# The last slot of a ring of gathered rows, fetched row by row through SyncE's queue

### What does this kernel compute?

```python
def graph_conv(x, row, col, etype, W):
    N, C = x.shape
    idx = row * N_EDGE_TYPE + etype
    gathered = x[col]
    s = jax.ops.segment_sum(gathered, idx, num_segments=N * N_EDGE_TYPE)
    cnt = jax.ops.segment_sum(jnp.ones((col.shape[0],), x.dtype), idx, num_segments=N * N_EDGE_TYPE)
    col_data = s / jnp.maximum(cnt, 1.0)[:, None]
    return col_data.reshape(N, N_EDGE_TYPE * C) @ W

h = silu(dual_gn(x, batch_id, gn1_w, gn1_b))
h = graph_conv(h, row, col, edge_type, conv1_w)
h = silu(dual_gn(h, batch_id, gn2_w, gn2_b))
h = graph_conv(h, row, col, edge_type, conv2_w)
return h + x
```

### Which lines change?

From the second turn on, slot 31 is no longer gathered by GpSimd. SyncE waits until the chunk that lay there before is multiplied, loads 128 row numbers into registers, 16 at a time, and issues one DMA of 1 KB for each row. TensorE waits for them by a new semaphore. The row numbers of all these chunks are copied once, at the start of the first pass, through DRAM onto one partition (`rows_at`).

```diff
--- before.py
+++ after.py
@@ -835,6 +835,7 @@
 
     hot_ready, added, done, cleared = sem(name + "hot"), sem(name + "added"), sem(name + "done"), sem(name + "cleared")
     arrived, before = S.arrived, round_of_gathers * (CHUNKS // RING) * 16
+    fetched, listed = sem(name + "fetched"), sem(name + "listed")
     with ExitStack() as ctx:
         hot = ctx.enter_context(nc.sbuf_tensor(name + "hots", [P, PAIR, P], FP32))
         rows = ctx.enter_context(nc.sbuf_tensor(name + "rows", [P, RING, CH], FP32))
@@ -844,11 +845,30 @@
             T = TypeWeights(nc, ctx, sem, name + "t_", E, counts)
         banks = [ctx.enter_context(nc.psum_tensor(f"{name}bank{u}", [P, 512], FP32)) for u in range(GRP // 2)]
         with nc.Block() as block:
+            @block.sync
+            def _(sp):
+                regs = [sp.alloc_register(f"{name}row{u}") for u in range(16)]
+                if round_of_gathers == 0:
+                    sp.dma_start(S.row_list.rearrange("i p -> p i"), E.take[:, RING - 1::RING], allow_slow_non_contiguous=True).then_inc(listed, 16)
+                    sp.wait_ge(listed, 16)
+                    sp.dma_start(S.rows_at[0:1, :], S.row_list.rearrange("(a i) p -> a (i p)", a=1)).then_inc(listed, 16)
+                    sp.wait_ge(listed, 32)
+                sp.sem_inc(fetched, 16)
+                for i in range(1, CHUNKS // RING):
+                    sp.wait_ge(done, i * RING + RING)
+                    for p in range(0, P, 16):
+                        sp.load(regs, S.rows_at[0:1, i * P + p:i * P + p + 16])
+                        at = [sp.snap(r, min_val=0, max_val=TYPES * TROWS - 1) for r in regs]
+                        for u in range(16):
+                            sp.dma_start(rows[p + u:p + u + 1, RING - 1, :], table[bass.ds(at[u], 1), :]).then_inc(fetched, 16)
+
             @block.gpsimd
             def _(pool):
                 for c in range(CHUNKS):
                     if c % GRP == 0 and c >= RING:
                         pool.wait_ge(done, c + GRP)
+                    if c % RING == RING - 1 and c >= RING:
+                        continue
                     pool.indirect_dma_start(rows[:, c % RING, :], None, table,
                                             bass.IndirectOffsetOnAxis(ap=E.take[:, c:c + 1], axis=0)).then_inc(arrived[c % RING], 16)
 
@@ -904,7 +924,11 @@
                             T.tensor(pe, S, None, i * 2 + (u // HALF + 2), g, True)
                         pe.wait_ge(hot_ready, i * RING + (u + 1))
                         pe.wait_ge(added, i * RING + (u + 1))
-                        pe.wait_ge(arrived[u], i * 16 + (before + 16))
+                        if u == RING - 1:
+                            pe.wait_ge(arrived[u], 16 * (round_of_gathers + 1))
+                            pe.wait_ge(fetched, i * (16 * P) + 16)
+                        else:
+                            pe.wait_ge(arrived[u], i * 16 + (before + 16))
                         pe.matmul(banks[u % len(banks)][:, 0:CH], hot[:, u % PAIR, :], rows[:, u, :], start=True, stop=True).then_inc(done, 1)
                         if counts and u % G4 == G4 - 1:
                             T.tensor(pe, S, i * 8 + (g + 8), i * 2 + (u // HALF + 2), g, False)
@@ -1775,6 +1799,7 @@
     feature_table = nc.dram_tensor("feature_table", [TYPES * TROWS, CH], FP32).ap()
     node_table = nc.dram_tensor("node_table", [BLOCKS * P, HROW], FP32).ap()
     sorted_codes = nc.dram_tensor("sorted_codes", [P * CHUNKS, 1], INT32).ap()
+    row_list = nc.dram_tensor("row_list", [CHUNKS // RING, P], INT32).ap()
     local_rows = nc.dram_tensor("local_rows", [CHUNKS, P], BF16).ap()
     with ExitStack() as ctx:
         S = Shared()
@@ -1808,6 +1833,7 @@
             S.row_i = keep(conv, "row_i", [P, 1], INT32)
             S.group_i, S.group_of, S.group_row = keep(conv, "group_i", [P, P], INT32), keep(conv, "group_of", [P, 1], INT32), keep(conv, "group_row", [P, 1])
             S.weight = keep(conv, "weight", [P, WIDE])
+            S.row_list, S.rows_at = row_list, keep(conv, "rows_at", [1, CHUNKS // RING * P], INT32)
             S.etype = keep(conv, "etype", [P, CHUNKS])
             counts = keep(conv, "counts", [P, BLOCKS, TYPES])
             with ExitStack() as lists:
```

### What does the profiler show before the change?

The page is one execution under the profiler, slowest core; times in us unless marked ns, Lnnn a source line. Parts: engine busy times, 40 slices in busy tenths (PEclk is TensorE's granted clock), DMA queues, the critical chain, the costliest instruction groups (busy, mean ns, idle before and its releaser), DMA issues. The chain is left out here.

```text
span 3088.2 us, 44663 instructions
## 1 busy us (share of the span) xinstructions
PE 2281.3 (74%) x9522; PEld 1442.7 (47%) x9522; DVE 2200.4 (71%) x6906; ACT 1325.5 (43%) x3162; POOL 1919.9 (62%) x1881
## 2 busy tenths in 40 slices
PE   6999256676668978777873588888883688888870
PEld 3555134443344543333331465566652466665650
DVE  7999168877766758888886366677767367776767
ACT  2676140000004355555553556556531655655621
POOL 1777677777760047777771277777761577777731
PEclk6999667888878999999996767878776677777775
DMA  2333133333343433333332344444440444444431
GB/s 76 95 88 97 28 86 104 105 105 104 105 99 119 151 118 103 104 103 103 103 103 23 110 125 127 123 132 131 133 82 17 140 123 130 129 121 130 122 52 43
DMA packets 158723, 316.02 MB, mean 102 GB/s; under 512 B 35721, under 2 KB 98674, under 8 KB 158578
## 3 DMA queue, kind: packets, MB, share of 16 engines
q0 software_dynamic: 86272, 221.95, 28.2%
q1 hardware_dynamic: 70538, 90.60, 8.6%
q10 hardware_dynamic: 1768, 1.83, 0.2%
HBM read 257.77 MB, written 56.25 MB: 102 GB/s over the span
## 5 line engine op out<-in xcount | busy, mean ns | idle before, releaser
L1448 POOL DMA_INDIRECT g_p_rows<-node_table,by_dst_take x832 | 847.8, 1019 | 433.2 <-issue 245.2
L852 POOL DMA_INDIRECT a_rows<-feature_table,by_src_take x832 | 800.9, 963 | 456.0 <-issue 232.7
L908 PE MATMUL a_bank<-a_rows,a_hots 128*128 128x256 f32 x1664 | 584.6, 455 | 197.3 <-DMA a_rows<-feature_table,by_src_take 110.3
L1652 PE MATMUL g_p_bank<-g_p_rows,g_p_hots 128*128 128x272 f32 x1664 | 658.3, 543 | 58.3 <-DVE g_p_rows L1486 37.3
L1477 DVE TENSOR_TENSOR acc<-acc,g_p_bank 128x272 f32 x832 | 358.6, 431 | 224.8 <-PE g_p_bank L1652 157.2
L908 PEld LDWEIGHTS a_bank<-a_rows,a_hots 128*128 128x128 f32 x1664 | 299.3, 214 | 440.4 <-issue 216.4
L1652 PEld LDWEIGHTS g_p_bank<-g_p_rows,g_p_hots 128*128 128x128 f32 x1664 | 394.4, 257 | 203.0 <-DVE acc L1477 88.1
L626 DVE TENSOR_TENSOR acc<-acc,a_bank 128x256 f32 x832 | 346.5, 416 | 96.3 <-PE a_bank L908 73.9
L603 DVE TENSOR_SCALAR a_hots<-col,by_src_local,weight 128x128 f32<-128x128 f32 x848 | 294.1, 349 | 98.9 <-PE a_bank L908 78.9
L1049 PE MATMUL f_py<-w_sb,f_ht 128*128 128x512 f32 (+1 forms) x800 | 324.6, 549 | 6.8 <-ACT f_ht L1019 6.8
L1012 POOL DMA_INDIRECT sorted_codes<-code_i,dest x200 | 239.4, 1197 | 137.6 <-issue 137.6
(11 more groups left out here) (377 smaller groups left out, 3351.8 us busy)
## 6 DMA issues: line engine op xcount, KB each, us to landing
feature_table<-f_y SPq DMA_DIRECT2D x50, 896.0 KB, 4.3
g_p_lists<-local_rows SPq DMA_DIRECT2D x52, 512.0 KB, 4.0
a_rows<-feature_table,by_src_take POOLq DMA_INDIRECT x832, 2.8
g_p_rows<-node_table,by_dst_take POOLq DMA_INDIRECT x832
node_table<-g_h SPq DMA_DIRECT2D x10, 660.0 KB, 3.4
w_sb<-in_L_gnn_conv_w SPq DMA_DIRECT2D x4, 896.0 KB, 8.7
sorted_codes<-code_i,dest POOLq DMA_INDIRECT x200
out<-x_sb SPq DMA_DIRECT2D x4, 640.0 KB
```

The source lines that it names most:

```text
L852: pool.indirect_dma_start(rows[:, c % RING, :], None, table, bass.IndirectOffsetOnAxis(ap=E.take[:, c:c + 1], axis=0)).then_inc(arrived[c ...
L908: pe.matmul(banks[u % len(banks)][:, 0:CH], hot[:, u % PAIR, :], rows[:, u, :], start=True, stop=True).then_inc(done, 1)
L1448: pool.indirect_dma_start(rows[:, c % SLOTS, 0:HROW], None, node_table, bass.IndirectOffsetOnAxis(ap=E.take[:, c:c + 1], axis=0)).then_inc ...
L1652: pe.matmul(banks[c % BANKS][:, 0:ACCW], hot[:, c % SLOTS, :], rows[:, c % SLOTS, :], start=True, stop=True).then_inc(summed, 1)
```

### What were the times without the change?

| | |
|---|---|
| median of 3 runs | 3085.55 us (3083.38 to 3094.91) |
| profiled execution | 3089.93 us, span 3088.2 us |
| PE, DVE, ACT, POOL busy | 74%, 71%, 43%, 62% of the span |
| gathers of the convolutions (L852, POOL) | 832, 800.9 us busy, mean 963 ns |
| their matmuls (L908, PE) | 1664, 584.6 us busy, mean 455 ns |
| their adds (L626, DVE) | 832, 346.5 us busy, mean 416 ns |
| first gather pass / second | from 391.6 us / to the last gather at 1634.8 us |
| granted TensorE clock, whole span | 0.812 |

### Did it help?

Run time went up by 22.6%.

The changed kernel took 3788.18 us (median of 4 runs, 3781.32 to 3791.27) against 3086.64 us before: a ratio of 1.2265, 95% interval 1.2235 to 1.2294. The profiled execution has a span of 3789.5 us.

A forecast was written before the change was run, and what follows sets the result against it. GpSimd's gathers were taken to set the pace, about 40 us a turn; SyncE's new loop would take 128 x 0.40 + 15 + 3 = 69 us, losing 29 us in each of 24 turns: 3750 us, range 3370 to 4400.

The forecast's parts named there:

- 76% busy in the second pass: Second pass before the change: TensorE and VectorE were taken to be busy for 76 to 85% of it.
- 128 issues at 0.40 us: SyncE's queue, each turn: 128 one-row fetches at 0.31 us plus an estimated 0.09 us each for register addresses.
- 8 loads at 1.92 us, 15 us: SyncE, each turn: 16 register loads before each 16 fetches, priced by VectorE's 1.92 us idle, 15 us in all.
- Landing, 3 us: End of SyncE's loop each turn: landing of the rows adds 2.8 us, the median of a gather, entered as 3.
- Shortened slightly by a faster start after each stall: Across 24 turns: the total loss of about 690 us includes a slight reduction from faster starts after stalls.
- the stated 29 us x 24: Both passes: twenty-four turns each lose 69 - 40.3 = 29 us, about 690 us in all.
- GpSimd's 24 gathers, 30 us: GpSimd's path, both passes: 24 gathers fewer at 1.25 us each take off 30 us, 1.0%.
- The lower end of the range, 3370 us: Whole kernel: the fastest time in the predicted range of 3370 to 4400 us.
- the floor of 3510 us: Whole kernel: 58 us a turn, with nothing charged for the register addresses, gives 3510 us.
- The way to the other side: SyncE's loop hides if issues take under 0.17 us and loads cost little: 3056 us; chance of faster 0.08.

### Why was the prediction right, and the step of it that was not?

**The main cause, shown: SyncE's chain of 128 issues and 8 register loads a turn takes 68.9 us on average, with its landing, where GpSimd's gathers took about 40, and TensorE waits for its end.** The pass can't overtake it, since SyncE may start only when the last chunk of the turn before is multiplied, and the last chunk of this turn needs all 128 rows. With 64 rows instead of 128 the kernel took 3063.2 us, with no fetch at all 3062.53, and with 128 it took 3788.18: nothing is lost until the chain is longer than the turn, and then all that is over. The kernels that fetch all 128 rows bear it out; the turn is the mean of the 24 in each trace, and 38.8 us is that of the kernel without fetches, where 31 gathers of 1.25 us set it:

| SyncE's work in a turn | turn, us | 24 x (turn - 38.8), us | time over the 3062.53 us without fetches |
|---|---|---|---|
| 128 issues from fixed rows, no registers | 40.5 | 41 | 43.5 |
| one register load, addresses kept | 47.1 | 199 | 197.5 |
| one register load, each address worked out | 59.5 | 497 | 498.4 |
| the change: 8 loads, each address worked out | 68.9 | 722 | 725.7 |

**Where the turn was put: right, and in part by luck.** The prediction forecast 69 us a turn and 3750 us in all; measured were 68.9 and 3788. Its terms missed in both directions, and the misses cancel: the issues came out 1.3 us above it, the loads 1.5 us below, the landing 0.4 us below. And it took TensorE to be 76% busy in the second pass before; the window gives 411.69 of 520 us, 79%, and 76% is GpSimd's share, which changes nothing in the sum.

- *128 issues at 0.40 us.* Measured 0.41. The parts were split otherwise: 0.31 was read from small transfers with fixed addresses, and 0.09 added for the register addresses, an estimate that no row stood behind. With fixed rows the kernel took 3106.06 us and its issues stood 0.294 us apart; with addresses that are kept from earlier rows 0.32; with each address worked out, 0.41. So registers cost 0.116 us an issue and not 0.09, of which working out the address is 0.09, and the fixed issue was 0.294 and not 0.31: two small misses that nearly cancel.
- *8 loads at 1.92 us, 15 us.* Measured, with the values taken from them, 8 x 1.7 = 14 us. The 1.92 us had been read off VectorE's idle time at the head of its own loop, which does the same work; here the load itself is 1.23 us, the values taken from it 2 x 0.18. Taking 7 of 8 loads away (the values still taken each time) saved 9.2 us a turn, with 3560.94 us in all.
- *Landing, 3 us.* SyncE waits 2.4 us a turn, from its last issue to the end of the last chunk's matmul.
- *"Shortened slightly by a faster start after each stall": wrong.* After a stall TensorE does run ahead through the chunks that are already there, from slot 0 to slot 30 in 30.7 us where it took 38 before, but then it stands at slot 31 for 35.3 us on average (846.4 us in 24 waits); nothing that happens inside the turn shortens SyncE's chain. This step failed, and leaving it out takes the forecast closer: the stated 29 us x 24 is 696, and 3086 + 696 = 3782.
- *GpSimd's 24 gathers, 30 us.* Measured 24 us, by the kernel that neither gathers nor fetches them (3062.53 against 3086.95). In the change nothing of it shows, since GpSimd waits 632.4 us.
- *The lower end of the range, 3370 us,* lies 140 us under the floor of 3510 us that the sum itself gives, and no term leads to it.

The way to the other side asked for less than 0.17 us an issue and cheap loads. Even with fixed rows and no loads an issue takes 0.294 us: 128 of them are 37.6 us, the turn is 40.5, and the kernel takes 3106.06 us against 3086.95 before.

The Trainium skill, in "Trainium Kernel Development and Optimization", section "Key Constraints", says that DMAs issued from SyncE's, ScalarE's and GpSimd's queues run on the same 16 DMA engines and that several issuers only save the sequencer's issue time. That the queues share the engines no run here shows. With the second half the runs agree: with 24 gathers left out and nothing fetched the kernel is 24 us faster, with 64 rows a turn fetched by SyncE it takes the same 3063 us, and what the change lost is SyncE's time to issue. GpSimd saves 1.25 us a turn, and SyncE spends 66.

The Trainium skill's page "DMA: Bandwidth & Descriptors", section "Anatomy of one DMA — SWDGE (gpsimd) path", puts the sequencer's dispatch of a DMA at about 50 ns. That is for a DMA issued by GpSimd; by that figure 128 issues would be 6.4 us, an estimate, and the fetch would hide. SyncE's rows here show 0.25 us for one with a fixed address and 0.294 us from one to the next, and the measurement decides.

### What carries over to other kernels?

Price a row-by-row fetch by its issues: rows x (issue + address work), plus the register loads, against the time that the buffer's turn leaves. Here it was free under that and paid in full over it, so compare the two before asking what the other engine saves. One indirect DMA that an engine issues in 1.25 us is a poor thing to trade for 128 issues of 0.41. And when an experiment takes a load away, look for what else falls with it: an address that no longer changes isn't worked out again.

### What did the runs show that was not expected?

- A DMA whose address comes from a register is itself issued faster than one with a fixed address (0.225 against 0.252 us); the move and the address work around it (0.029 and 0.037 us, and the gaps between them) make it dearer, 0.32 us with a kept address and 0.41 with a new one against 0.294.
- Loading 16 registers from SBUF took SyncE 1.13 to 1.40 us. The Trainium skill puts the floor of a tensor_load at about 600 ns, in "DMA: Bandwidth & Descriptors", section "Latency and other measured facts"; the loads here lie at twice that, for 16 values each.
- Outside the passes the changed kernel's attention part, from the end of the second pass, took 1453.2 us against 1444.6. The other kernels, which don't touch that part either, took 1441.3 to 1450.7 us there, each in one profiled execution; whether the 8.6 us are more than scatter no run here settles.
